# Attention: half of each second pair addition by an accumulating DMA, and a new schedule of sums, maxima and results

**Trace summary.** The page is one execution under the profiler, slowest core; times in us unless marked ns, Lnnn a source line. Parts: engine busy times, 40 slices in busy tenths (PEclk is TensorE's granted clock), DMA queues, the critical chain, the costliest instruction groups (busy, mean ns, idle before and its releaser), DMA issues.

```text
span 1347.8 us, 18180 instructions
## 1 busy us (share of the span) xinstructions
PE 1281.0 (95%) x6986; PEld 555.5 (41%) x6986; DVE 817.6 (61%) x1434; ACT 461.4 (34%) x820; POOL 643.6 (48%) x272
## 2 busy tenths in 40 slices
PE   6698787999999999999999999999999999999998
PEld 3455454444444432222222222224455444444443
DVE  7992992143335568888888888834565462453622
ACT  3683011101111146666666666672234001010000
POOL 5005606270003257788778877884036353454510
PEclk9889697999999999999999999999999999999999
DMA  8381212020004220100010001000046143452401
GB/s 335 103 312 56 101 47 94 17 79 0 0 18 137 86 63 19 36 19 18 19 37 19 19 19 36 1 1 1 0 137 192 63 141 94 141 156 73 130 0 62
DMA packets 38621, 97.17 MB, mean 72 GB/s; under 512 B 6160, under 2 KB 16400, under 8 KB 38544
## 3 DMA queue, kind: packets, MB, share of 16 engines
q1 hardware_dynamic: 37392, 91.94, 21.0%
q10 hardware_dynamic: 1152, 4.19, 0.8%
HBM read 85.49 MB, written 10.49 MB: 71 GB/s over the span
## 4 chain that ended last, share of the span: by engine, by line
PE 82%; DVE 12%; issue 2%; POOL 2%; ACT 1%; DMA 1%; SPq 0%; ACTq 0%; POOLq 0%; DVEq 0%
PE bank L563 49%; PE bank L776 11%; PE bank L763 8%; PE bank L815 6%; DVE mxp L1366 3%; PE bank L578 2%; PE bank L582 2%; PE bank L638 1%; POOL R L536 1%; DVE R L1172 1%; DVE xn L1207 1%; DVE xn L1356 1%; DVE stats L1185 1%; PE bank L655 1%; DVE XTl L1266 1%
## 5 line engine op out<-in xcount | busy, mean ns | idle before, releaser
L1366 DVE TENSOR_REDUCE mxp<-bank 128x1 f32<-128x512 f32 x512 | 320.2, 680 | 76.5 <-PE bank L763 75.8
L536 POOL TENSOR_TENSOR R<-R 128x2048 f32<-128x2048 f32 x64 | 290.0, 4533 | 73.0 <-ACT R L1078 73.0
L1078 ACT ACTIVATE R<-bank 128x512 f32<-128x512 f32 x512 | 271.5, 603 | 139.5 <-PE bank L815 135.3
L563 PE MATMUL bank<-XTh,R 128*128 128x512 bf16 x896 | 276.7, 380 | 0.0
L563 PE MATMUL bank<-R 128*128 128x512 bf16 x960 | 209.2, 379 | 0.0
L481 POOL TENSOR_TENSOR R<-stage_w,zero 128x1024 f32 x36 | 70.6, 1962 | 242.8 <-DMA stage_w<-wts_in 119.8
L563 PE MATMUL bank<-XTl,R 128*128 128x512 bf16 x448 | 170.3, 380 | 0.0
L551 POOL TENSOR_TENSOR R<-stage_w,R 128x1024 bf16<-128x1024 f32 x32 | 72.3, 2275 | 157.5 <-DVE R L1513 89.5
L563 PEld LDWEIGHTS bank<-R 128*128 128x128 bf16 (+1 forms) x960 | 93.9, 98 | 113.3
L763 PE MATMUL bank<-R 96*128 96x512 bf16 x352 | 134.6, 382 | 3.2 <-DVE R L1394 1.4
L776 PE MATMUL bank<-R,stage_c 128*32 128x512 f32 x1024 | 136.3, 604 | 0.2 <-ACT stage_c L1063 0.2
(11 more groups left out here) (176 smaller groups left out, 1455.6 us busy)
## 6 DMA issues: line engine op xcount, KB each, us to landing
stage_w<-wts_in SPq DMA_DIRECT2D x36, 512.0 KB, 3.6
stage_w<-w_in SPq DMA_DIRECT2D x32, 512.0 KB, 3.7
stage_c<-w_in SPq DMA_DIRECT2D x32, 512.0 KB, 3.6
R<-q_scr SPq DMA_DIRECT2D x48, 128.0 KB, 2.4
XTh<-ctx_nat_in SPq DMA_DIRECT2D x11, 512.0 KB, 5.3
XTh<-ctx_t_in SPq DMA_DIRECT2D x9, 512.0 KB, 5.7
X<-x_in SPq DMA_DIRECT2D x8, 512.0 KB, 8.0
q_scr<-R SPq DMA_DIRECT2D x32, 128.0 KB, 1.8
```

The source lines that it names most:

```text
L536: pool.tensor_tensor(PS[j % 2], PB[2 * j % 4], PB[2 * j % 4 + 1], ALU.add).then_inc(p_add, 1)
L563: mm = pe.matmul(o, a, m, start=first and a is ah and bs is bh, stop=last and a is al)
L1078: act.activation(PB[kt % 4][:, h * S:(h + 1) * S], bank[t_bank(g, t)][:, :], ACT.Exp, scale=float(HD) ** -0.5).then_inc(exp_done, 1)
L1366: dve.tensor_reduce(mxp[head // REP % 2][:, m, n // 2, n % 2:n % 2 + 1], bank[s_bank(u)][:, :], AX.X, ALU.max).then_inc(s_max, 1)
```

**Timings so far.**

| What | Value |
|---|---|
| median of 3 runs (lowest, highest) | 1346.97 us (1346.01, 1347.67) |
| profiled execution, its own time | 1349.66 us |
| its span | 1347.8 us |
| busy over the span: TensorE, VectorE, ScalarE, GpSimd | 1281.0, 817.6, 461.4, 643.6 us |
| one pair addition on GpSimd (L536), mean of 64 | 4.533 us |
| start of GpSimd's third pair addition in two groups running | 703.22 and 730.10 us |
| 835 to 870 us: busy TensorE, VectorE, ScalarE, GpSimd | 34.85, 30.40, 23.32, 27.52 us |

**Computes.**

```python
q = (query @ Wq).reshape(b, sq, NUM_HEADS, HEAD_DIM).transpose(0, 2, 1, 3)
k = (key @ Wk).reshape(b, sk, NUM_KV_HEADS, HEAD_DIM).transpose(0, 2, 1, 3)
v = (value @ Wv).reshape(b, sk, NUM_KV_HEADS, HEAD_DIM).transpose(0, 2, 1, 3)
...
scores = jnp.einsum('bhqd,bhkd->bhqk', q, k) * scale
probs = jax.nn.softmax(scores, axis=-1)
out = jnp.einsum('bhqk,bhkd->bhqd', probs, v)
out = out.transpose(0, 2, 1, 3).reshape(b, sq, DIM)
return out @ Wo
```

**Modification.** GpSimd still makes four pair sums in each group, but a DMA with addition adds the second into the first and the fourth into the third. TensorE sums two buffers instead of four, at steps 2 and 18 of the next group. The scores and maxima run 20 steps ahead instead of 12, spread over more places of the query phase, and the turn of the maxima moves from step 24 to 16. The reciprocals of a group come one group later, at steps 2, 6, 10 and 14, and ScalarE writes the upper part of the result. After the last group, the last sum stands behind output tile 1 instead of output tile 0.

```diff
@@ -45,7 +45,6 @@
 WT_AT = {name: sum(n for _, n in WT_LAYOUT[:i]) for i, (name, _) in enumerate(WT_LAYOUT)}
 SC_S1, SC_Z1, SC_S2, SC_Z2, SC_GX, SC_GF, SC_GB, SC_GL = 0, 1, 2, 3, 4, 6, 8, 11
 N_SC = 14
-O_STEPS = 3
 RING_E = 4
 
 
@@ -64,11 +63,14 @@
 Q_EARLY = 2
 Q_TURN = 14
 Q_KEYS = 3
-LEAD = 12
+LEAD = 20
 ROWS = REP * TB
-TURN_AT = 24
-ROW_LO_AT = 26
+TURN_AT = 16
+ROW_LO_AT = 18
 T_BANKS = (2, 3, 4)
+TOTAL_AT = (2, 18)
+SUM_OUT_AT = 20
+O_HI_AT = 28
 
 
 def scores_in(item):
@@ -123,7 +125,8 @@
         XTl = sb("XTl", [P, KT * TT * P], BF16)
         R = [sb(f"R{i}", [P, KT * D], BF16) for i in range(6)]
         V = sb("V", [P, B * KT * KVD], F32)
-        stage_w = [sb(f"stage_w{i}", [P, D], F32) for i in range(2)]
+        stage_pair = sb("stage_pair", [P, 2 * D], F32)
+        stage_w = [stage_pair[:, i * D:(i + 1) * D] for i in range(2)]
         stage_c = [sb(f"stage_c{i}", [P, D], F32) for i in range(2)]
         xn = [sb(f"xn{i}", [P, D], F32) for i in range(2)]
         identf = sb("identf", [P, P], F32)
@@ -193,7 +196,7 @@
         QS = [R[1][:, i * REP * S:(i + 1) * REP * S] for i in range(3)]
         KS = [R[1][:, 3 * REP * S + i * SC:3 * REP * S + (i + 1) * SC] for i in range(2)] + [stage_c[1][:, 0:S].bitcast(BF16)]
         VS = [stage_c[1][:, S + i * KT * HD:S + (i + 1) * KT * HD] for i in range(2)]
-        PS = [R[4][:, :].bitcast(F32)[:, i * REP * S:(i + 1) * REP * S] for i in range(2)]
+        PS = [R[4][:, :].bitcast(F32)[:, i * REP * S:(i + 1) * REP * S] for i in range(2)] + [stage_pair[:, :]]
         o_raw = [stage_c[0][:, i * S:(i + 1) * S] for i in range(2)]
         p_sum = xn[0][:, 0:S]
         rec, onat = xn[1][:, 0:S], xn[1][:, S:]
@@ -280,11 +283,14 @@
         exp_done = sem("exp_done")
         pv_mm = sem("pv_mm")
         p_add = sem("p_add")
+        ps_sum = [sem(f"ps_sum{i}") for i in range(2)]
         one_mm = sem("one_mm")
         o_out = sem("o_out")
         sum_out = sem("sum_out")
         rec_done = sem("rec_done")
-        o_step = sem("o_step")
+        o_mul = sem("o_mul")
+        o_hi = sem("o_hi")
+        o_lo = sem("o_lo")
         abs_done = sem("abs_done")
         lg_mm = sem("lg_mm")
         as_mm = sem("as_mm")
@@ -307,6 +313,10 @@
         x_out = sem("x_out")
 
         block = ctx.enter_context(nc.Block())
+
+        def o_cols(g):
+            b, kv = divmod(g, KV_HEADS)
+            return slice(kv * D + b * S, kv * D + (b + 1) * S)
 
         def W1_N(s):
 
@@ -448,7 +458,7 @@
                                  w[bass.ds(e, 1), c].rearrange("o p n -> (o p) n")).then_inc(expert_in(n + c)[0], 16)
 
             sp.wait_ge(wt_done, N_WT)
-            sp.wait_ge(o_step, O_STEPS * GROUPS)
+            sp.wait_ge(o_lo, GROUPS)
             sp.wait_ge(st_mm, STEPS * GROUPS)
             e = expert(0)
             load_expert(W1_N(0), w1, e, 0, KT)
@@ -515,30 +525,40 @@
 
             def divide(g):
 
-                b, kv = divmod(g, KV_HEADS)
-                cols = slice(kv * D + b * S, kv * D + (b + 1) * S)
                 if g > 0:
-                    pool.wait_ge(o_step, O_STEPS * g)
+                    pool.wait_ge(o_lo, g)
                 pool.wait_ge(rec_done, 4 * (g + 1))
-                pool.tensor_tensor(onat, o_raw[g % 2], rec, ALU.mult).then_inc(o_step, 1)
-                pool.wait_ge(o_step, O_STEPS * g + 1)
-                pool.tensor_tensor(XTh[:, cols], onat, zero[:, :].to_broadcast([P, S]), ALU.add).then_inc(o_step, 1)
-                pool.wait_ge(o_step, O_STEPS * g + 2)
-                pool.tensor_tensor(XTl[:, cols], onat, XTh[:, cols], ALU.subtract).then_inc(o_step, 1)
+                pool.tensor_tensor(onat, o_raw[g % 2], rec, ALU.mult).then_inc(o_mul, 1)
+
+            def divided_lo(g):
+                cols = o_cols(g)
+                pool.wait_ge(o_hi, g + 1)
+                pool.tensor_tensor(XTl[:, cols], onat, XTh[:, cols], ALU.subtract).then_inc(o_lo, 1)
 
             for slot in range(4):
                 pool.wait_ge(q_out[slot], 16 * 2 * B * KT // 4)
             for g in range(GROUPS):
                 for j in range(KT // 2):
                     pool.wait_ge(exp_done, STEPS * g + 2 * REP * (j + 1))
-                    if 4 * g + j >= 2:
-                        pool.wait_ge(one_mm, 4 * g + j - 1)
-                    pool.tensor_tensor(PS[j % 2], PB[2 * j % 4], PB[2 * j % 4 + 1], ALU.add).then_inc(p_add, 1)
+                    if j == 3:
+                        pool.wait_ge(ps_sum[0], 16 * (g + 1))
+                    elif g > 0 and j == 1:
+                        pool.wait_ge(ps_sum[1], 16 * g)
+                    elif g > 0:
+                        pool.wait_ge(one_mm, 2 * (g - 1) + j // 2 + 1)
+                    pool.tensor_tensor(PS[(0, 1, 2, 1)[j]], PB[2 * j % 4], PB[2 * j % 4 + 1], ALU.add).then_inc(p_add, 1)
+                    if j % 2 == 1:
+                        pool.wait_ge(p_add, 4 * g + j + 1)
+                        pool.dma_start(PS[j - 1], PS[1], accum_op=ALU.add).then_inc(ps_sum[j // 2], 16)
                     if j == 0 and 1 <= g < GROUPS - 1:
                         stage_values(g + 1)
-                    if g > 0 and j == (1 if g == GROUPS - 1 else KT // 2 - 1):
-                        divide(g - 1)
-            divide(GROUPS - 1)
+                    if g >= 2 and j == 1:
+                        divide(g - 2)
+                    if g >= 2 and j == 2:
+                        divided_lo(g - 2)
+            for g in range(GROUPS - 2, GROUPS):
+                divide(g)
+                divided_lo(g)
 
 
             for n in range(N_WT, N_WT + 2 * KT * SLOTS):
@@ -731,8 +751,8 @@
                 if item >= 4:
                     pe.wait_ge(q_lo, item - 3)
                 for k in range(KT):
-                    if k % 2 == 1:
-                        for n in steps[k // 2:k // 2 + 1]:
+                    if k > 0:
+                        for n in steps[(k - 1) * len(steps) // (KT - 1):k * len(steps) // (KT - 1)]:
                             if n % STEPS == 0:
                                 loaded(n // STEPS)
                             score_step(n)
@@ -789,10 +809,10 @@
 
             def total(g, j):
 
-                pe.wait_ge(p_add, 4 * g + j + 1)
+                pe.wait_ge(ps_sum[j], 16 * (g + 1))
                 if j == 0 and g > 0:
                     pe.wait_ge(sum_out, g)
-                over_keys(bank[6], onesf[:, 0:HD], PS[j % 2], j == 0, j == KT // 2 - 1).then_inc(one_mm, 1)
+                over_keys(bank[6], onesf[:, 0:HD], PS[2 * j], j == 0, j == 1).then_inc(one_mm, 1)
 
             def loaded(g):
                 pe.wait_ge(qk_in[g % 3], 96 * (g // 3 + 1))
@@ -821,11 +841,8 @@
                             weigh(g, t // 4 - 1)
                         elif g > 0:
                             weigh(g - 1, KT - 1)
-                    if t % 8 == 2:
-                        if t > 10:
-                            total(g, t // 8 - 2)
-                        elif g > 0:
-                            total(g - 1, KT // 2 - 2 + t // 8)
+                    if g > 0 and t in TOTAL_AT:
+                        total(g - 1, TOTAL_AT.index(t))
 
 
             for item in range(Q_EARLY, B * KT):
@@ -871,20 +888,20 @@
                           AM[:, b, :, :].rearrange("p a t -> p (a t)"), start=True, stop=True).then_inc(as_mm, 1)
 
             pe.wait_ge(wt_done, N_WT)
-            pe.wait_ge(o_step, O_STEPS * KV_HEADS)
+            pe.wait_ge(o_lo, KV_HEADS)
             pe.wait_ge(s_max, STEPS * GROUPS)
             output_tile(0)
-            total(GROUPS - 1, KT // 2 - 2)
             weigh(GROUPS - 1, KT - 1)
-            total(GROUPS - 1, KT // 2 - 1)
+            total(GROUPS - 1, 0)
             output_tile(1)
+            total(GROUPS - 1, 1)
             pe.wait_ge(o_out, GROUPS)
             pe.wait_ge(sum_out, GROUPS)
             turn(0)
             for t in range(2, TB):
                 output_tile(t)
                 turn(t - 1)
-            pe.wait_ge(o_step, O_STEPS * GROUPS)
+            pe.wait_ge(o_lo, GROUPS)
             output_tile(TB)
             turn(TB - 1)
             output_tile(TB + 1)
@@ -1059,11 +1076,15 @@
             def outputs_out(g):
                 act.wait_ge(pv_mm, KT * (g + 1))
                 if g >= 2:
-                    act.wait_ge(o_step, O_STEPS * (g - 2) + 1)
+                    act.wait_ge(o_mul, g - 1)
                 act.activation(o_raw[g % 2], bank[5][:, :], ACT.Copy).then_inc(o_out, 1)
 
+            def divided_hi(g):
+                act.wait_ge(o_mul, g + 1)
+                act.activation(XTh[:, o_cols(g)], onat, ACT.Copy).then_inc(o_hi, 1)
+
             def sums_out(g):
-                act.wait_ge(one_mm, 4 * (g + 1))
+                act.wait_ge(one_mm, 2 * (g + 1))
                 if g > 0:
                     act.wait_ge(rec_done, 4 * g)
                 act.activation(p_sum, bank[6][:, :], ACT.Copy).then_inc(sum_out, 1)
@@ -1081,8 +1102,10 @@
```

(16 more changed lines are left out.)

**Forecast.** TensorE was taken to set the pace in attention. The terms -27.5 + 7 + 6 + 1 = -13.5 us gave 1333.5 us, predicted as 1333 us, range 1321 to 1370.

**After the run.** The edit hardly moved the run time (-0.49%).

The kernel after the change takes 1341.12 us (median of 14 runs, 1337.4 to 1350.0) against 1348.56 us before (14 runs, 1344.03 to 1352.75). The ratio is 0.9951, 95% interval 0.9931 to 0.9970, so about 6.6 us less. The forecast was 13.5 us less.

A forecast was written before the change was run, and what follows sets the result against it.

The forecast's parts named there:

- Worth of a sum: On TensorE in attention: a `total` costs 0.86 us; 2 of 4 left in each of 16 groups gives 27.5 us less.
- Reciprocals in the first half of a group make VectorE the pace: Attention steps 2-14: VectorE needs 13.0 us against TensorE's 12.2; 0.5 us in each of 14 groups, 7 us given back.
- The accumulating DMA just fits: GpSimd's pair buffer in attention: copy and issue may take 8 us; 7 to 8 us expected, the largest doubt.
- The forecast's bound with everything doubled: Accumulating 1 MB transfer in attention: an estimated 6 us plain, 10.4 us with everything doubled.
- Attention as a whole: Attention before its end: 27.5 us less from sums, with 7 us for reciprocals and 1 us for ScalarE given back.
- the forecast's 1 us for ScalarE's copies and the last steps without scores: Attention: ScalarE's extra copies and eight more steps without scores at the end give back 1 us.
- The end of attention: Last sum behind output tile 1: TensorE waits for the last reciprocals and tile 0's normalisation; 6 us given back.
- a DMA of 10 us: Attention, strongest way to slower: accumulating DMA takes 10 us, a group 29 us, time about 1390 us; slower by over 0.2%: 0.27.

**Why the forecast had the right sign and half the size.**

The main cause of the outcome: attention gained 18.4 us because TensorE sums two buffers a group instead of four, and 10.8 us of it were given back at its end, because the last group's last sum was put behind output tile 1.

1. Worth of a sum, 0.86 us, 32 fewer, 27.5 us: right. With the reciprocals cut to 8 columns in both kernels, a group falls from 26.49 to 24.76 us, which is 2 x 0.86.
2. Reciprocals in the first half of a group make VectorE the pace: the mechanism was right, the size in part luck. The forecast gave 0.5 us a group, and the change gave back 0.45 us (1.72 less 1.27), about 6.3 us over 14 groups. But leaving most of the reciprocals out saves 0.86 us a group after the change and 0.40 us before it. The forecast counted no cost before the change and too little behind it, and the two errors cancelled.
3. The accumulating DMA just fits, forecast 7 to 8 us from issue to landing: right in size. It lands in 7.0 us. Taking all 32 of them out left the group at 25.62 us. The Trainium skill, "DMA: Bandwidth & Descriptors", section "Anatomy of one DMA — SWDGE (gpsimd) path", fits a DMA issued by GpSimd as 2.0 us plus the bytes over 436 GB/s, so an estimated 4.4 us for 1 MB; these accumulate, and the trace's 7.0 us decides. The forecast's bound with everything doubled, 10.4 us, did not come. That reads and writes overlap was its reason for less, and no run shows that by itself.
4. Attention as a whole: 19.5 us less forecast (27.5 less 7 and 1), 18.4 us measured. The rest is small and was not foreseen. In the last group TensorE waits 1.2 us for a DMA. In the first group GpSimd comes late from splitting weights, so ScalarE waits 2.0 us for the buffer ring and TensorE with it; before the change ScalarE waited 2.1 us there too, but TensorE only 0.36 us. With these, 27.5 less 6.3, 1.2 and 2.0 is 18.0 us. No run prices the forecast's 1 us for ScalarE's copies and the last steps without scores by itself.
5. The end of attention, forecast 6 us, measured 10.8 us: this is the step that failed. The forecast said that the last reciprocals and tile 0's normalisation take about 6 us after the sum while TensorE waits, and read that from VectorE's queue alone (926.08 to 932.54 us before the change, 6.5 us). TensorE waited 9.60 us. In ScalarE's queue the root for tile 0 stands behind its new copy of the upper part, which waits for GpSimd's multiplication, which waits for the reciprocals. That puts multiplication, copy and a table load of 1.28 us on the chain. Moving the root ahead cut TensorE's wait from 9.60 to 6.61 us, so 3.0 us of it were this part, and what is left is what VectorE's queue gave. The Trainium skill, "ScalarE activation tables: per-element evaluation and per-set limits", section "What a function is on this engine", counts one table load as 1283 ns; the trace agrees, with 1.28 us. The rest, about 1.2 us, is the clock: after the wait 0.56 of full speed was granted in 921.6 to 926 us, against 1.00 in 912 to 925 us before the change, and eight transposes took 1.94 instead of 1.04 us. So of the 4.8 us that this term was short, about 3.0 us are ScalarE's queue, 1.2 us the clock and 0.6 us the copy of the sum and the small operations.

With the last group's last pair summed on TensorE instead of by a DMA, and the sums behind output tile 0, the same stretch took 25.3 instead of 35.4 us and the kernel 1335.9 us, ratio 0.9895 against 0.9951. That kernel keeps 31 of the 32 DMAs and gains 14 us against the forecast's 13.5, so these 31 are not what ate the gain. With all four sums back on TensorE and the last ones behind output tile 0, but ScalarE's queue as in the change, the stretch took 24.4 us and TensorE did not wait, so the place of the last sum decides. The last DMA still has a part in that choice, which the forecast didn't look at. It is issued late:

```profile
897.22 0.87 POOL L552 DMA_DIRECT2D stage_pair<-R  x1 [0.30 <-POOL R L549]
```

At 7.0 us it lands at about 904.2 us, an estimate, while TensorE is through with output tile 0 and the other last sum at about 900.4 us. So the last sum behind output tile 0 would have to wait some 4 us for this DMA; no run tried that.

The way by which the time might have ended slower, a DMA of 10 us, was a fair doubt: GpSimd waited for a DMA three times between 500 and 860 us, up to 1.3 us, so there was not much to spare.

What stays open: putting the four sums back with the rest of the change kept took 1390.47 us in all, but through a new wait of ScalarE for the reciprocals, so it does not price the DMA. And the spread of the runs: the first group took 26.0 us in the profiled run of the kernel after, but 30.0 us with the root moved ahead and 29.0 us with the last pair summed on TensorE, which don't touch it. There TensorE's wait was 3.39 and 2.07 us, and the clock then fell to 0.50. The runs of the kernel after with the lowest mean clock (0.970 to 0.973) are the four of 1345.7 to 1350.0 us, but no run singled this out. It hides small effects: with the root moved ahead the median is that of the change as made (1340.89 against 1341.12 us), but the three lowest runs of each, 1334.1 to 1334.4 and 1337.4 to 1337.5 us, lie 3.1 us apart, as the timeline's 3.0 us would have it. These runs are picked from their sets by their times, so that supports the 3.0 us and does not prove it.

**What to carry to other kernels.**

Where work leaves the bounding engine in a steady loop, its worth can be read from two starts in the timeline; then look at the last round separately, because there the moved work has nothing left to hide behind. When an engine gets a new instruction that waits for another engine, read its queue, not only that of the engine you watch: everything behind it inherits that wait. If a slower way to combine data saves the loop time, the last round may do better the old way.

**What the runs showed of the hardware.**

- A DMA that adds 1 MB from SBUF into SBUF, float32, 128 partitions of 8 KB, landed in 7.0 us, with 0.87 us on GpSimd to issue it (1.01 us the first time). Beside it, the loads of 128 KB still landed in 2.4 us and those of 64 KB in 2.1 us, as before.
- GpSimd's additions of 4.53 us took up to 4.84 us when one began right behind the issue of such a DMA. In the kernel without these DMAs none took over 4.6 us.
- In a window with a wait of TensorE of 9.6 us the granted clock was 0.70 of full speed, and 0.56 in the 4.4 us behind it. In the first group of attention it was 0.50, the lower level of 1.2 GHz, behind a wait of 3.39 us in one run and of 2.07 us in another, but stayed at 1.00 behind waits of 2.00, 2.05 and 2.10 us in three others.
- The change of ScalarE from a copy to a square root took one table load of 1.28 us: in the kernel after, the copy ended at 918.22 us, and the root began at 919.53 us.
